# The low half of the scattered rows: GpSimd in place of VectorE for two groups of tiles

**Profiler page.** The page is one execution under the profiler, slowest core; times in us unless marked ns, Lnnn a source line. Parts: engine busy times, 40 slices in busy tenths (PEclk is TensorE's granted clock), DMA queues, the critical chain, the costliest instruction groups (busy, mean ns, idle before and its releaser), DMA issues.

```text
span 1246.1 us, 25709 instructions
## 1 busy us (share of the span) xinstructions
PE 1056.9 (85%) x7839; PEld 855.6 (69%) x7839; DVE 752.6 (60%) x2181; ACT 701.2 (56%) x1544; POOL 542.2 (44%) x600
## 2 busy tenths in 40 slices
PE   5988358968999898999888799888999979999890
PEld 4743247866887766768775577775876867898790
DVE  7857878636334855576855556686665785555132
ACT  3767255834566466566655466555756656655340
POOL 3036225765772750000077775037046327613764
PEclk9989569989999899999999899999999999999895
DMA  6159323444343421111235532112133423434552
GB/s 171 35 171 376 98 56 81 134 113 121 108 133 65 99 63 35 35 36 47 52 94 169 153 88 71 46 52 80 39 75 92 81 72 92 105 88 105 129 146 63
DMA packets 189036, 120.50 MB, mean 97 GB/s; under 512 B 110234, under 2 KB 170608, under 8 KB 188656
## 3 DMA queue, kind: packets, MB, share of 16 engines
q1 hardware_dynamic: 167792, 71.10, 22.7%
q0 software_dynamic: 21120, 47.81, 13.1%
HBM read 35.21 MB, written 60.42 MB: 77 GB/s over the span
## 4 chain that ended last, share of the span: by engine, by line
PE 55%; DVE 21%; POOL 9%; ACT 6%; issue 6%; DMA 3%; DVEq 0%; SPq 0%; ACTq 0%; POOLq 0%
PE ps L893 17%; POOL slots_in L686 6%; PE ps L877 4%; PE ps L878 4%; PE ps L879 4%; PE ps L960 3%; PE ps L789 3%; PE ps L962 3%; PE ps L961 3%; ACT hid L1223 2%; PE ps L754 2%; DVE x_tok L1637 2%; POOL arena L699 2%; PE ps L763 2%; PE ps L932 2%
## 5 line engine op out<-in xcount | busy, mean ns | idle before, releaser
L699 POOL DMA_INDIRECT arena<-slots_out,slot x256 | 249.4, 974 | 179.0 <-issue 121.0
L686 POOL DMA_INDIRECT slots_in<-hid,slot x208 | 206.3, 992 | 201.6 <-PE ps L879 101.5
L1223 ACT ACTIVATE hid<-ps,bsum 128x256 f32<-128x256 f32 (+2 forms) x312 | 154.7, 565 | 119.2 <-PE ps L972 87.0
L877 PE MATMUL ps<-hid,W1h 128*128 128x256 f16 x708 | 198.8, 281 | 18.8 <-DMA hid<-slots_in 17.5
L1172 ACT ACTIVATE arena<-ps,eb 128x256 f32<-128x256 f32 x356 | 143.2, 473 | 99.5 <-PE ps L879 98.3
L878 PE MATMUL ps<-hid,W1h 128*128 128x256 f16 x708 | 198.7, 281 | 0.0
L879 PE MATMUL ps<-hid,W1l 128*128 128x256 f16 x708 | 198.5, 280 | 0.0
L1172 ACT ACTIVATE hid<-ps,eb 128x256 f32<-128x256 f32 x352 | 141.3, 473 | 88.9 <-PE ps L879 87.7
L893 PE MATMUL ps<-W,arena 128*128 x1424 | 177.9, 279 | 6.1 <-DVE hid L1625 6.1
L893 PE MATMUL ps<-W,hid 128*128 x1408 | 174.1, 277 | 5.6 <-DVE hid L1625 5.0
L893 PEld LDWEIGHTS ps<-W,arena 128*128 128x128 f32 x1424 | 170.1, 196 | 8.7 <-issue 7.2
(11 more groups left out here) (251 smaller groups left out, 1872.8 us busy)
## 6 DMA issues: line engine op xcount, KB each, us to landing
slots_out<-hid SPq DMA_DIRECT2D x177, 128.0 KB
slots_in<-xl POOLq DMA_DIRECT2D x52, 256.0 KB, 10.6
arena<-in_L_ffn_W SPq DMA_DIRECT2D x16, 256.0 KB, 2.6
arena<-slots_out,slot POOLq DMA_INDIRECT x256
out<-x_tok SPq DMA_DIRECT2D x16, 256.0 KB
slots_in<-hid,slot POOLq DMA_INDIRECT x208
hid<-slots_in SPq DMA_TRANSPOSE x177
W_split<-arena SPq DMA_DIRECT2D x16, 128.0 KB
```

The source lines that it names most:

```text
L686: pool.indirect_dma_start(slots_in[b], bass.IndirectOffsetOnAxis(ap=slot[:, l, k, t:t + 1], axis=0), lnh[t // 4][:, t % 4, :], None).then_ ...
L699: pool.indirect_dma_start(ygat[:, t % (4 * RINGC), k, :], None, slots_out[inst], bass.IndirectOffsetOnAxis(ap=slot[:, l, k, t:t + 1], axis ...
L877: mm(o, wh, b[:, 0:BLK], start=True, stop=False)
L1223: act.activation(gate[:, gt, 0:w], ps[:, gt, 0:w], ACT.Tanh, scale=(1.0 if gt == 2 else 0.5) / (SC * HSC), bias=bsum[:, (p - 1) * 4 + gt:( ...
```

**Timings so far.**

- median of 3 runs: 1248.26 us (1247.27 to 1252.33)
- the profiled execution: 1247.89 us, span 1246.1 us
- TensorE (matmul): 1056.9 us busy, 85% of the span
- VectorE: 752.6 us, 60%
- ScalarE: 701.2 us, 56%
- GpSimd: 542.2 us, 44%
- GpSimd's scatters from `hid`: 208 of 992 ns
- the chain that ended last, by engine: PE 55%, DVE 21%, POOL 9%, ACT 6%, issue 6%, DMA 3%

**Reference program.**

```python
x = x + graph0(layernorm(x), adj)          # graph convolution with batch norms
x = x + moe0(layernorm(x))                 # the change lies in the routing of this one
x = x + graph1(layernorm(x), adj)          # graph convolution, then small LSTMs
x = x + moe1(layernorm(x))

def moe(xt):                               # xt: 8192 tokens of 128 values
    w, idx = top_k(xt @ Wr + br, 2)        # softmax weights of the best two of eight experts
    y_e = gelu(xn @ W1[e] + b1[e]) @ W2[e] + b2[e]     # hidden size 512
    return sum over the two of w * y_idx
```

**Patch.** For the first two groups, `SPLIT_BY_POOL`, the subtraction that makes the low half of `lnh` is taken by GpSimd at the same step of the list, `PT`. The subtraction is 128 partitions by 512 elements, f32 less f16, into f16; there are two in the first group and six in the second. Chunks from the third group on stay with VectorE. VectorE's normalisation, which reuses the buffer `lnx` after four chunks, waits for `tokens_low`, where it waited for `tokens_high`.

```diff
+SPLIT_BY_POOL = (0, 1)
...
+            def split_tokens(inst, q):
+                pool.wait_ge(tokens_high, q + 1)
+                v = lnh[q - GROUPS[inst][0] * NCH]
+                pool.tensor_tensor(v[:, :, D:2 * D], lnx[:, q % 4 * 4:q % 4 * 4 + 4, :], v[:, :, 0:D], ALU.subtract)\
+                    .then_inc(tokens_low, 1)
+
             for s in plan:
-                if s[0] == "Z":
+                if s[0] == "PT" and s[1] in SPLIT_BY_POOL:
+                    split_tokens(*s[1:])
+                elif s[0] == "Z":
                     scatter(*s[1:])
...
                 if q >= 4:
                     dve.wait_ge(tokens_turned, q - 3)
-                    dve.wait_ge(tokens_high, q - 3)
+                    dve.wait_ge(tokens_low, q - 3)
...
-                dve.wait_ge(tokens_high, q + 1)
-                v = lnh[t0 // 4]
-                last = tt(v[:, :, D:2 * D], lnx[:, q % 4 * 4:q % 4 * 4 + 4, :], v[:, :, 0:D], ALU.subtract)
-                last.then_inc(tokens_low, 1)
+                if inst not in SPLIT_BY_POOL:
+                    dve.wait_ge(tokens_high, q + 1)
+                    v = lnh[t0 // 4]
+                    tt(v[:, :, D:2 * D], lnx[:, q % 4 * 4:q % 4 * 4 + 4, :], v[:, :, 0:D], ALU.subtract)\
+                        .then_inc(tokens_low, 1)
```

**Forecast.** It took a serial handover as the bound: VectorE's routing, GpSimd's sixteen scatters, first block load, TensorE's queue order. 1248.26 less 0.2, perhaps partly taken back, gave likeliest 1248 us, range 1243.5 to 1252.5.

**After the run.** Run time stayed within half a per cent, up by 0.36%.

The changed kernel takes 1253.79 us (median of 12 runs, 1251.45 to 1258.06); the kernel before took 1249.03 us beside it (median of 12, 1246.59 to 1252.92). The ratio is 1.0036, with a 95% interval of 1.0021 to 1.0051: slower by 4.5 us, give or take 1.9. The profiled execution took 1254.16 us, span 1252.4 us.

A forecast was written before the change was run, and what follows sets the result against it.

The forecast's parts named there:

- some slowing of VectorE's small operations in the first group: First group: VectorE's small operations may slow while GpSimd reads beside them, taking back something of the 0.2 us; no size given.
- the first group: Two subtractions leave VectorE; without the one at 136.50 the second router split starts sooner, 0.23 us at most on the path.
- the price of one subtraction: GpSimd's time for one subtraction, estimated at two to three times VectorE's 0.68 us: 1.4 to 2.0 us.
- the 3.6 us saved there shorten a wait and nothing else: Second group: six subtractions of about 0.6 us leave VectorE, but TensorE's queue sets the last chunk's turn at 175.43.
- the strongest way to the other side: GpSimd's first subtraction far over 2 us, VectorE stalling in both groups: 8 us, 1256; slower by over 0.5%: chance 0.09.
- late handover: Second group: GpSimd starts subtracting behind its scatters, 167.8 against VectorE's 164.5; forecast to leave room before 175.43.

**Why the prediction was wrong.**

It said 1248 us, 1243.5 to 1252.5, with a gain of 0.2 us in the first group, a saving in the second that shortens a wait, and nothing else beyond some slowing of VectorE's small operations in the first group. The median was 1253.79 us.

**Main cause.** GpSimd's subtractions cost time outside themselves, in two ways. First, VectorE is held beside them. Four that ran back to back held one operation of VectorE, its half of splitting a weight of the second layer into two f16 parts, for 5.44 us (0.69 before), and the second group's scatter began 1.69 us later, counted from the first one. Second, once GpSimd has run such a subtraction, the indirect DMAs that it issues take it 9 ns more each (median 967 for 958), and in every trace with subtractions TensorE's clock stays low for longer behind the second group's scatter. With the change for the first group alone there is no hold, and the kernel took 1251.96 us, ratio 1.0028 (1.0013 to 1.0043); with zeros written by GpSimd in place of that subtraction it took 1248.72 us, 0.9998 (0.9986 to 1.0009). So of the 4.5 us this second part is likely the larger: 2.4 us by the medians and 3.5 by the ratio, whose interval is 1.6 to 5.4 us. The times do not separate the two parts, since the whole change's interval (1.0021 to 1.0051) holds 1.0028. The traces do: from the first scatter to the last gather the change added 4.8 us (1094.2 for 1089.4), of which 1.7 stand before the second group's first scatter.

**Right: the first group.** It was said to gain 0.23 us at most. From the group's first normalisation to its first scatter it took 14.35 us, 14.57 before: 0.22 us sooner. VectorE's split there reads PSUM and took 0.69 us beside GpSimd, as before.

**Right, but too dear: the price of one subtraction.** It was put at two to three times VectorE's time, 1.4 to 2.0 us. It took 1.15 us, 1.7 times VectorE's 0.68. The Trainium skill, page "GPSIMD Engine Reference", section "Engine selection", has an elementwise operation of two inputs at about twice VectorE's time; the trace is a little under that.

**Wrong: "the 3.6 us saved there shorten a wait and nothing else".** This step took VectorE's and GpSimd's work in the second group as independent. The prediction did name VectorE's standing still beside GpSimd, by turns at the memory, as the strongest way to the other side, but in both groups and with a first subtraction far over 2 us; that one took 1.15 us, and VectorE was held in the second group alone. With eight subtractions that no other engine waits for, added to the kernel before, it took 1257.11 us, 1.0057 (1.0038 to 1.0075), and VectorE's weight split took 5.45 us. A late handover cannot explain that. The Trainium skill, page "SBUF — State Buffer", section "Who interferes with whom", says that an operation of VectorE with two inputs from SBUF contends with a GpSimd operation that reads SBUF, that one in a two-port mode contends with GpSimd, and that whichever issues second blocks until the first has finished. The traces agree on who is held: operations with two tensors from SBUF stretched to 5.44 us, and, with that split moved ahead in the list, two normalisations with one such tensor each to 3.55 us (0.60 before), while those with an input from PSUM kept their 0.69 us. In which mode the normalisation ran no run shows. The traces show one thing more. The split stands at 168.87, ahead of the first subtraction of the burst at 169.28, and yet all four went before it. It is not always so: with the subtractions that no other engine waits for, an operation of VectorE beside two of them in the first group took 1.66 us and ended at 139.07, while the second still ran; the two took 2.71 us in place of 2.26, so there GpSimd was held in its turn.

Why 5.44 us of hold cost only 1.69: TensorE takes its work in a fixed order, and the turn of the second group's last chunk but one, which needs a normalisation held up behind the split, stands ahead of the first expert block. That block waited for its data until 172.50 anyway, counted in the kernel before, so the first part of the hold fell into that wait. The last chunk's turn behind the block came 2.40 us later, counted from the first scatter (179.35 for 175.43, less 1.52); it then took 0.69 us in place of 0.95, and 1.69 us were left at the second group's first scatter.

**Left out: what the operation does to the scatters behind it.** No row of before could show it, since GpSimd ran no such operation there. In the page after, scatters and gathers hold 7% of the chain (8% before, 100 us of 1246.1), by estimate about 100 issues; at 9 ns that is 0.9 us.

**Left out: the clock.** Behind the second group's scatter TensorE idles until that group's first expert block is loaded. In the 8.1 us from its restart the mean granted clock was 0.83, 0.78 and 0.79 in the three traces in which GpSimd ran no subtraction (958 to 959 ns for an indirect DMA), and 0.65 to 0.67 in the five in which it did (967 or 968 ns). Among the five is the kernel before with only two subtractions added, at 113 us, long before the scatters, whose results no one uses. That is about 1.1 us. A second stretch goes the same way: in 14 us that begin 26 us after the restart, the clock was 0.88 in those three traces and 0.76 in four of the five, another 1.7 us. In the profile after it was 1.00 there. The kernel before, the first group alone, and the whole change:

```profile
285.90:299.90 14.00, 10.79 (x83) 10.01 (x83) 7.07 (x23) 4.29 (x13) 8.07 (x9) 0.88 0.37 105
```

```profile
286.20:300.20 14.00, 10.71 (x73) 9.54 (x71) 6.00 (x19) 3.94 (x10) 6.99 (x8) 0.76 0.26 71
```

```profile
289.00:303.00 14.00, 10.80 (x97) 9.89 (x96) 8.58 (x31) 5.12 (x14) 7.15 (x8) 1.00 0.38 109
```

With the first group alone, the time from the first scatter to the last gather grew by 3.6 us (1093.0 for 1089.4): 0.7 up to the first gather and 2.9 behind it, where the two stretches of clock account for 8.1 x 0.17 + 14 x 0.12 = 3.1. So there the clock is the larger part, and the issues are the smaller one. For the whole change the hold's 1.7, the clock's 1.3 and the issues' 0.9, less 0.2 in the first group, make 3.7 of the 4.5 us; the rest lies within the interval.

**Open.** Why an issue takes 9 ns longer after a subtraction, and not after a fill with zeros, was not found out. Nor was it isolated whether and how the slower issues bring about the longer stretch at the lower clock; that they go together is all that eight traces show. TensorE had been idle ahead of the restart for 8.8 to 9.8 us in the three traces without subtractions and for 9.9 to 12.7 us in the five with them. Each kernel left one trace, and its times spread over some 4 to 8 us, so it is not known whether another execution of the kernel before would show the lower clock too. In the kernel before with two subtractions added at 113 us, the indirect DMAs and the clock changed as described, but the time, 1251.36 us, 1.0012 (0.9995 to 1.0028), is not clear of no loss.

**What to carry to other kernels.**

Work handed to GpSimd is not priced by its own time alone: look for what VectorE reads beside it (two tensors from SBUF, or a normalisation from SBUF to SBUF) and avoid bursts there, since four operations that followed each other closely held VectorE until the last. Where GpSimd also issues indirect DMAs, compare the median of an issue before and after; a per cent on a hundred issues in a row is a microsecond. And test such a move with the operation on a scratch tile first: if the kernel is slower with results that nobody uses, the loss does not come from a late handover.

**What the runs showed of the hardware.**

- After two subtractions of 128x512 at 113 us, GpSimd's later indirect DMAs were slower, by the median 967 for 958 ns (scatters) and 952 for 944 ns (gathers), over more than 1,100 us; the shortest scatter took 963 for 954 ns. Fills with zeros at the same steps as the first group's subtractions left them at 958 ns.
- Four subtractions of GpSimd in a row held one VectorE operation for 5.44 us, and in another run for 5.45 us; it ended only behind the last of them. Beside two in a row another took 1.66 us and ended before the second, which itself ended late (2.71 us for the two in place of 2.26).
- One f32 normalisation of 128x128, with a single tensor from SBUF, is held too: two in a row took 3.55 us beside three of GpSimd's subtractions, where they take 0.60.
